# Three of the seven group stores issued behind the last load of the mask instead of between the loads

## The chip, the cores and the metric

The kernel runs on one core of a Trainium2 chip, in one launch. The metric is the device time of that launch in microseconds (us), lower is better. Runs of this kernel agree within some tenths of a microsecond.

## What is computed

There are 32 samples of 32 tokens with 512 features (`x`), one 512 x 512 mask of int32 per sample, a coefficient per sample, one dense layer `W`, `bias`, and a table of sixteen 32 x 32 matrices from which each sample picks one.

```
x1  = x + einsum('bsi,oi->bso', x, W) + bias + coeff[b] * einsum('bsi,bio->bso', x, 2*mask - 1)
out = x1 + einsum('bct,bcd->bdt', x1, weights[condition])
```

All is float32, the mask int32. The masks are 32 MB and are used once; everything else that is read is about 3 MB, and the output is 2 MB.

## The kernel before

**Tiling.** The 32 samples are eight groups (`g`, 0 to 7) of four (`j`, 0 to 3). A group has 4 x 32 = 128 output rows, so one group of the output is a tile of 128 x 512 float32, 256 KB. One sample's mask is a tile of 128 x 2048 int32, 1 MB. The masks go through eight slots (`raw`, SLOTS = 8), the masks converted to float go through eight others (`sgn`).

**One sample.** SyncE (SP) starts the transfer of the mask, `load_mask` (L134 to L138). VectorE (DVE) turns it into (2*mask - 1)*coeff, `convert` (L282), and counts the semaphore `signs` up. TensorE (PE) multiplies the sample by `W` plus identity (L386), then by the converted mask (L391), into one bank of PSUM. ScalarE (ACT) copies the bank to `x1` (L210).

**One group.** When four samples are in `x1`, PE applies the chosen 32 x 32 matrices (`second_stage`, L406), DVE adds the bias (`finish`, L300), writes the group to `y[:, g, :]` and counts `y_ready` up. `y` has a place for each group, so no store ever has to be done before something else can be written. DVE's program is written out by hand: `finish(g)` and then the four converts of group g + 2, and so on.

**The end.** The last two masks come in six pieces (`PIECES`: 512, 512, 512, 256, 128 and 128 KB), converted by DVE (L290) and ACT (L217) in turns. The last group is stored in three parts, behind waits of their own: 96 rows (192 KB) and 32 rows of the left half (32 KB) from SP (L161, L163), 32 rows of the right half (32 KB) from ACT (L236).

**What orders the transfers.** Except for four small inputs and that last part, SP issues every transfer, all on one queue and in the order of its program; where an instruction of SP waits, all that follow it wait too. A mask load from the ninth on waits for `signs`, that is for its slot's last user to be converted. A store of a group, `store(g)` (L140 to L142), waits for `y_ready`. In the kernel before SP's program reads:

```
for b in range(B - 2):
    load_mask(b)
    ...
    g = (b - 2 * SLOTS - BG + 1) // BG
    if b % BG == BG - 1 and 0 <= g < EARLY:
        store(g)
```

With SLOTS = 8, BG = 4 and EARLY = 3 this puts `store(0)` behind the load of sample 19, `store(1)` behind that of sample 23 and `store(2)` behind that of sample 27. Groups 3 to 6 are stored behind the six pieces, and the last group behind those. Samples are counted from 0.

Of the kernel before, what the change touches and what calls it, by code (L numbers as in the profile page):

```python
# [14 lines left out]
def cond_resid_kernel(  # L15
# [20 lines left out]
    BG = P // S  # L36
    G = B // BG
    SLOTS = 2 * BG
    EARLY = 3
    LAST = G - 1  # L40
    HALF = D // 2

# [10 lines left out]
    with ExitStack() as ctx:  # L53
# [79 lines left out]
        @block.sync  # L133
        def _(sp):  # L134
            def load_mask(b):
                if b >= SLOTS:
                    sp.wait_ge(signs, b - SLOTS + 1)
                sp.dma_start(raw[:, b % SLOTS, :], mask_v[b, :, :]).then_inc(mask_landed[b % SLOTS], 16)  # L138

            def store(g):  # L140
                sp.wait_ge(y_ready, g + 1)
                sp.dma_start(out_v[g, :, :], y[:, g, :]).then_inc(stored, 16)  # L142

            sp.dma_start(w_in, w_v).then_inc(w_landed, 16)
            sp.dma_start(x_in[:, 0, :], x_v[0, :, :]).then_inc(x_landed[0], 16)


            for b in range(B - 2):
                load_mask(b)
                if b == 2:  # L150
                    sp.dma_start(x_in[:, 1, :], x_v[1, :, :]).then_inc(x_landed[1], 16)
                g = (b - 2 * SLOTS - BG + 1) // BG
                if b % BG == BG - 1 and 0 <= g < EARLY:
                    store(g)
            for n, (j, lo, hi) in enumerate(PIECES):
                sp.wait_ge(signs, B - SLOTS - BG + j + 1)
                sp.dma_start(raw[:, BG + j, lo:hi], mask_v[BG * LAST + j, :, lo:hi]).then_inc(piece_landed[n], 16)
            for g in range(EARLY, LAST):
                store(g)
            sp.wait_ge(y_ready, LAST + 1)  # L160
            sp.dma_start(out_v[LAST, 0:P - S, :], y[0:P - S, LAST, :]).then_inc(last_stored, 16)  # L161
            sp.wait_ge(y_ready, LAST + 2)
            sp.dma_start(out_v[LAST, P - S:P, 0:HALF], y[P - S:P, LAST, 0:HALF]).then_inc(last_stored, 16)  # L163
            sp.wait_ge(last_stored, 48)
            sp.wait_ge(stored, 16 * LAST)
# [353 lines left out]
```

## Time and profile before

| | |
|---|---|
| median of 3 runs | 101.75 us (101.72 to 102.26) |
| the profiled execution's own time | 101.78 us |
| its span, first to last instruction | 100.0 us |
| moved by DMA in the span | 38.96 MB, 390 GB/s on average |
| PE, DVE, ACT busy | 84%, 55.5%, 27% of the span |
| TensorE's granted clock | 0.966 of full speed on average |

Durations in the rows are of the profiled execution; microseconds in the rows are counted from the start of its span. The time is 1.78 us longer than the span; that part lies before the first and behind the last instruction of the program.

### The profile page before, as it was taken

Reading aid. Unit: us, or ns where it says so; the run is one execution under the profiler, and the core shown is the slowest. Engines: PE = TensorE matmul, PEld = TensorE weight load, DVE = VectorE, ACT = ScalarE, POOL = GpSimd, SP = SyncE. Lnnn points to the kernel's source line nnn. Section 1 sums busy time; section 2 is a strip of 40 time slices with the busy share of each in tenths; the row PEclk is TensorE's granted clock in tenths of the full one; section 3 lists DMA queues with packets and bytes.
Section 4 is the critical chain, followed back from the end, with each engine's and each line's share of the span. In section 5 each row is a group of like instructions: output and inputs, shape, how many; then the busy total and the mean of one; then the engine's idle time right before and its main releaser. Section 6 shows DMA issues by size and latency. Waiting matters only on the chain.

```text
span 100.0 us, 1603 instructions
## 1 busy us (share of the span) xinstructions
PE 84.0 (84%) x678; PEld 30.9 (31%) x678; DVE 55.5 (55%) x61; ACT 27.2 (27%) x44; POOL 4.0 (4%) x8
## 2 busy tenths in 40 slices
PE   0069969999999999999999999759875987779970
PEld 0068941312273355223332232102110221122420
DVE  2023479247059903998558555855575555555761
ACT  1302342200362330224223322222222222227730
POOL 3000000006600000000000000000000000000000
PEclk9999999855899999999999999999999999999999
DMA  2999999999999999999999999999999999999833
GB/s 39 390 352 419 419 423 426 426 426 419 410 423 426 419 423 419 416 416 426 419 419 419 416 423 415 441 423 419 402 433 419 419 422 420 418 410 388 305 129 105
DMA packets 6876, 38.96 MB, mean 390 GB/s; under 512 B 805, under 2 KB 1125, under 8 KB 2646
## 3 DMA queue, kind: packets, MB, share of 16 engines
q1 hardware_dynamic: 6784, 38.77, 94.9%
q8 instruction: 5, 0.08, 0.3%
q10 hardware_dynamic: 86, 0.10, 0.3%
q14 instruction: 1, 0.01, 0.0%
HBM read 36.77 MB, written 2.10 MB: 389 GB/s over the span
## 4 chain that ended last, share of the span: by engine, by line
DMA 43%; PE 41%; DVE 10%; issue 3%; DVEq 1%
DMA raw<-in_mask_Bx4096x_ik_dram 38%; PE acc L391 11%; PE acc L386 10%; DVE sgn L282 8%; DMA x<-in_L_cond_W_dram 5%; PE gat L433 4%; PE mix L406 3%; PE acc L347 2%; PE acc L350 2%; PE gat L456 2%; PE mix L365 2%; PE acc L365 1%; PE acc L348 1%; DVE y L300 1%; PE mix L423 1%
## 5 line engine op out<-in xcount | busy, mean ns | idle before, releaser
L282 DVE TENSOR_SCALAR sgn<-raw,twice_c,minus_c 128x2048 f32<-128x2048 int32 x30 | 39.5, 1340 | 18.0 <-DMA raw<-in_mask_Bx4096x_ik_dram 16.8
L391 PE MATMUL acc<-sgn,xT 128*32 128x512 f32 (+1 forms) x256 | 34.4, 604 | 6.1 <-DVE sgn L282 6.1
L386 PE MATMUL acc<-wT,xT 128*32 128x512 f32 (+1 forms) x256 | 34.3, 612 | 0.9 <-DVE xT L270 0.9
L210 ACT ACTIVATE x<-acc 128x512 f32<-128x512 f32 x31 | 18.5, 597 | 53.6 <-PE acc L391 53.5
L391 PEld LDWEIGHTS acc<-sgn,xT 128*32 128x32 f32 x256 | 7.5, 112 | 29.3 <-DVE sgn L282 18.4
L386 PEld LDWEIGHTS acc<-wT,xT 128*32 128x32 f32 x256 | 8.2, 113 | 20.7 <-issue 20.6
L406 PE MATMUL mix<-x,w2r 128*32 128x512 f32 x62 | 8.4, 594 | 0.0
L347 PE MATMUL acc<-ident,x 128*128 128x128 f32 x8 | 2.7, 429 | 5.9 <-DMA x<-in_L_cond_W_dram 5.9
L300 DVE SCALAR_TENSOR_TENSOR y<-bias_all,w2r,mix 128x512 f32<-128x512 f32 (+1 forms) x8 | 5.9, 742 | 1.9 <-PE mix L406 1.9
L179 POOL TENSOR_TENSOR w2r<-w,ident_c 128x1024 f32<-128x1024 f32 x1 | 3.2, 3200 | 21.9 <-DVE w L295 21.9
L347 PEld LDWEIGHTS acc<-ident,x 128*128 128x128 f32 x8 | 2.2, 323 | 5.9 <-issue 5.9
L433 PE MATMUL gat<-x,onehot 16*128 16x512 f32 x4 | 3.7, 1049 | 0.0
L295 DVE STREAM_TRANSPOSE w<-gat 128x512 f32<-128x512 f32 x2 | 1.9, 1027 | 3.1 <-PE gat L433 3.1
L290 DVE TENSOR_SCALAR sgn<-raw,twice_c,minus_c 128x512 f32<-128x512 int32 (+2 forms) x4 | 2.3, 580 | 1.8 <-PE acc L391 1.2
L257 DVE COPY wT<-acc 128x512 f32<-128x512 f32 x2 | 1.4, 692 | 3.3 <-PE acc L350 1.8
L217 ACT ACTIVATE sgn<-raw,minus_c,twice_c 128x1024 f32<-128x1024 int32 (+2 forms) x3 | 2.7, 886 | 1.4 <-DMA raw<-in_mask_Bx4096x_ik_dram 1.4
L406 PEld LDWEIGHTS mix<-x,w2r 128*32 128x32 f32 x62 | 1.9, 110 | 3.6 <-issue 3.6
L193 ACT ACTIVATE wT<-acc 128x512 f32<-128x512 f32 x2 | 1.2, 597 | 6.7 <-PE acc L350 6.7
L270 DVE COPY xT<-gat 128x512 f32<-128x512 f32 x1 | 0.7, 691 | 4.0 <-PE gat L365 4.0
L246 DVE TENSOR_SCALAR wrap<-cond_row 1x32 f32<-1x32 int32 x1 | 0.2, 170 | 4.9 <-DMA bias_row<-in_L_cond_b_dram 4.9
L350 PE MATMUL acc<-ident,x 128*128 128x128 f32 x12 | 2.7, 350 | 0.0
L350 PEld LDWEIGHTS acc<-ident,x 128*128 128x128 f32 x12 | 2.2, 218 | 0.1
(46 smaller groups left out, 34.0 us busy)
## 6 DMA issues: line engine op xcount, KB each, us to landing
raw<-in_mask_Bx4096x_ik_dram SPq DMA_DIRECT2D x30, 1024.0 KB, 19.1
sgn<-in_x_dram SPq DMA_DIRECT2D x2, 1024.0 KB, 11.7
out_dram<-y SPq DMA_DIRECT2D x7, 256.0 KB, 13.0
raw<-in_mask_Bx4096x_ik_dram SPq DMA_DIRECT2D x3, 512.0 KB, 18.6
x<-in_L_cond_W_dram SPq DMA_DIRECT2D x1, 1024.0 KB, 5.0
raw<-in_mask_Bx4096x_ik_dram SPq DMA_DIRECT2D x1, 256.0 KB, 18.8
raw<-in_mask_Bx4096x_ik_dram SPq DMA_DIRECT2D x2, 128.0 KB, 18.3
out_dram<-y SPq DMA_DIRECT2D x1, 192.0 KB, 2.1
```

The lines of the kernel that those rows point to most:

```text
L179: nc.gpsimd.tensor_tensor(w2r[:, :, 0:BG * C].rearrange("p g (b d) -> p g b d", b=BG), w2[:, :, :].rearrange("p (g b) d -> p g b d", b=BG) ...
L210: nc.scalar.activation(x1[:, b % SLOTS, :], acc[j][:, :], ACT.Copy).then_inc(x1_ready, 1)
L217: nc.scalar.activation(sgn[:, BG + j, lo:hi], raw[:, BG + j, lo:hi], ACT.Identity, bias=minus_c[:, b:b + 1], scale=twice_c[:, b:b + 1]).th ...
L282: nc.vector.tensor_scalar(sgn[:, b % SLOTS, :], raw[:, b % SLOTS, :], twice_c[:, b:b + 1], minus_c[:, b:b + 1], ALU.mult, ALU.add).then_in ...
L300: nc.vector.scalar_tensor_tensor(y[p0:p1, g, lo:hi], bias_all[p0:p1, lo:hi], w2r[p0:p1, g, BG * C:BG * C + 1], bank, ALU.mult, ALU.add).th ...
L347: nc.tensor.matmul(to, block_w, ident[:, :], start=True, stop=False)
L350: last = nc.tensor.transpose(to, block_w, ident[:, :])
L365: last = nc.tensor.transpose(xtr[n][t][:, :].rearrange("p (i r) -> p r i", r=T)[:, r, :], x_in[:, n, D * r:D * r + D].rearrange("p (a t) - ...
L386: nc.tensor.matmul(bank[S * t:S * t + S, 0:w], x_of(g, j, t), wT[:, D * t + lo:D * t + lo + w], start=True, stop=False)
L391: return nc.tensor.matmul(bank[S * t:S * t + S, 0:w], x_of(g, j, t), sgn[:, slot, D * t + lo:D * t + lo + w], start=False, stop=True)
L406: return nc.tensor.matmul(bank[S * j:S * j + S, 0:w], w2r[:, g, C * j:C * j + C], x1[:, (BG * g + j) % SLOTS, lo:lo + w], start=True, stop ...
L433: last = nc.tensor.matmul(gat[n][:, :], onehot[:, :, :].rearrange("n t b -> n (t b)"), cw.rearrange("n (c d) -> n d c", c=C)[:, n * NCOND: ...
```

## The change

SP's program no longer has stores between the loads. It issues the 30 mask loads, the six pieces, and then `store(0)` to `store(6)` in order. The constant `EARLY` is gone. No transfer, no wait and no instruction of another engine is added or taken away, and sizes are the same.

```diff
-    EARLY = 3
...
             for b in range(B - 2):
                 load_mask(b)
                 if b == 2:
                     sp.dma_start(x_in[:, 1, :], x_v[1, :, :]).then_inc(x_landed[1], 16)
-                g = (b - 2 * SLOTS - BG + 1) // BG
-                if b % BG == BG - 1 and 0 <= g < EARLY:
-                    store(g)
             for n, (j, lo, hi) in enumerate(PIECES):
                 sp.wait_ge(signs, B - SLOTS - BG + j + 1)
                 sp.dma_start(raw[:, BG + j, lo:hi], mask_v[BG * LAST + j, :, lo:hi]).then_inc(piece_landed[n], 16)
-            for g in range(EARLY, LAST):
+
+            for g in range(LAST):
                 store(g)
```

The two places where the order of SP's instructions differs lie between the ninth mask load and the end of SP's program. Before (`raw<-` rows are mask loads, `out_dram<-y` rows are stores, xN is the count of equal instructions in a row):

```order
6 L138 DMA raw<-in_mask_Bx4096x_ik_dram 128x2048 [waits signs] x12
7 L142 DMA out_dram<-y 128x512 [waits y_ready]
8 L138 DMA raw<-in_mask_Bx4096x_ik_dram 128x2048 [waits signs] x4
9 L142 DMA out_dram<-y 128x512 [waits y_ready]
10 L138 DMA raw<-in_mask_Bx4096x_ik_dram 128x2048 [waits signs] x4
11 L142 DMA out_dram<-y 128x512 [waits y_ready]
12 L138 DMA raw<-in_mask_Bx4096x_ik_dram 128x2048 [waits signs] x2
13 L157 DMA raw<-in_mask_Bx4096x_ik_dram 128x1024 [waits signs] x3
14 L157 DMA raw<-in_mask_Bx4096x_ik_dram 128x512 [waits signs]
15 L157 DMA raw<-in_mask_Bx4096x_ik_dram 128x256 [waits signs] x2
16 L142 DMA out_dram<-y 128x512 [waits y_ready] x4
```

The rows 7, 9 and 11 are `store(0)`, `store(1)` and `store(2)`. Behind them stand 10, 6 and 2 whole masks, and the six pieces.

The same stretch of SP's program with the change (its line numbers are lower, since lines were taken out):

```order
6 L137 DMA raw<-in_mask_Bx4096x_ik_dram 128x2048 [waits signs] x22
7 L151 DMA raw<-in_mask_Bx4096x_ik_dram 128x1024 [waits signs] x3
8 L151 DMA raw<-in_mask_Bx4096x_ik_dram 128x512 [waits signs]
9 L151 DMA raw<-in_mask_Bx4096x_ik_dram 128x256 [waits signs] x2
10 L141 DMA out_dram<-y 128x512 [waits y_ready] x7
11 L156 DMA out_dram<-y 96x512 [waits y_ready]
12 L158 DMA out_dram<-y 32x256 [waits y_ready]
```

All 22 loads stand together, and seven stores in place of four follow the pieces. The three moved stores now stand ahead of `store(3)` to `store(6)` and of the last group's parts.

## Rows read from the trace of the kernel before

**Rows 1.** The page: DMA's busy tenths in 40 slices, and GB/s moved.
```profile
DMA  2999999999999999999999999999999999999833
GB/s 39 390 352 419 419 423 426 426 426 419 410 423 426 419 423 419 416 416 426 419 419 419 416 423 415 441 423 419 402 433 419 419 422 420 418 410 388 305 129 105
```

**Rows 2.** The chain of waits from 62 us: start us, us, what; then DMA issues to landing.
```profile
67.00 19.67 DMA raw<-in_mask_Bx4096x_ik_dram
86.67 0.02 issue
86.69 1.36 DVE sgn L282
...
88.09 1.07 PE acc L391 x8
...
95.49 0.78 PE mix L406 x4
...
raw<-in_mask_Bx4096x_ik_dram SPq DMA_DIRECT2D x30, 1024.0 KB, 19.1
```

**Rows 3.** DVE's timeline from 62 us: start, us, line, [idle before <-releaser].
```profile
62.51 1.35 DVE L282 TENSOR_SCALAR sgn<-raw,twice_c,minus_c 128x2048 f32<-128x2048 int32 x1 [1.12 <-DMA raw<-in_mask_Bx4096x_ik_dram]
...
65.62 1.34 DVE L282 TENSOR_SCALAR sgn<-raw,twice_c,minus_c 128x2048 f32<-128x2048 int32 x1 [1.11 <-DMA raw<-in_mask_Bx4096x_ik_dram]
...
73.05 1.35 DVE L282 TENSOR_SCALAR sgn<-raw,twice_c,minus_c 128x2048 f32<-128x2048 int32 x1 [1.11 <-DMA raw<-in_mask_Bx4096x_ik_dram]
...
76.14 1.35 DVE L282 TENSOR_SCALAR sgn<-raw,twice_c,minus_c 128x2048 f32<-128x2048 int32 x1 [1.09 <-DMA raw<-in_mask_Bx4096x_ik_dram]
...
83.58 1.35 DVE L282 TENSOR_SCALAR sgn<-raw,twice_c,minus_c 128x2048 f32<-128x2048 int32 x1 [1.11 <-DMA raw<-in_mask_Bx4096x_ik_dram]
...
86.69 1.35 DVE L282 TENSOR_SCALAR sgn<-raw,twice_c,minus_c 128x2048 f32<-128x2048 int32 x1 [1.11 <-DMA raw<-in_mask_Bx4096x_ik_dram]
```

**Rows 4.** DVE's timeline from 91 us, same columns.
```profile
93.03 1.68 DVE L290 TENSOR_SCALAR sgn<-raw,twice_c,minus_c 128x512 f32<-128x512 int32 x3 [0.45 <-DMA raw<-in_mask_Bx4096x_ik_dram]
94.63 0.74 DVE L300 SCALAR_TENSOR_TENSOR y<-bias_all,w2r,mix 128x512 f32<-128x512 f32 x1
```

**Rows 5.** Timeline from 80 us, DMA issues of SP and ACT.
```profile
76.05 4.90 SPq L157 DMA_DIRECT2D raw<-in_mask_Bx4096x_ik_dram  x1
...
81.00 14.73 SPq L142 DMA_DIRECT2D out_dram<-y  x4
...
97.07 0.35 SPq L161 DMA_DIRECT2D out_dram<-y  x1
...
98.00 0.34 ACTq L236 DMA_DIRECT2D out_dram<-y  x1
```

**Rows 6.** Stores of L142 (issue ns min/median/max, start us) and time to landing.
```profile
L142 SPq DMA_DIRECT2D out_dram<-y x7: 332/432/2137, 45.6 to 95.4; - x7
...
L142 SPq DMA_DIRECT2D out_dram<-y x1: 915/915/915, 85.6 to 85.6; - x1
...
DMA to landing us min/median/max: 10.6/10.6/10.6
...
L142 SPq DMA_DIRECT2D out_dram<-y x1: 332/332/332, 95.4 to 95.4; - x1
...
DMA to landing us min/median/max: 2.0/2.0/2.0
```

**Rows 7.** The last two SP stores and ACT's last one, time to landing.
```profile
out_dram<-y SPq DMA_DIRECT2D x1, 192.0 KB, 2.1
...
out_dram<-y SPq DMA_DIRECT2D x1, 32.0 KB, 1.8
out_dram<-y ACTq DMA_DIRECT2D x1, 32.0 KB, 1.6
```

**Rows 8.** Busy time by stretch: us, engines (xcount), PEclk, DMA share, GB/s.
```profile
60.00:70.00 10.00, 8.28 (x76) 2.02 (x72) 6.04 (x5) 2.39 (x4) 0.00 (x0) 1.00 1.02 424
...
80.00:90.00 10.00, 7.79 (x72) 2.02 (x72) 5.49 (x5) 2.39 (x4) 0.00 (x0) 1.00 1.01 417
...
94.30:96.20 1.90, 1.89 (x27) 1.02 (x25) 1.07 (x2) 1.46 (x4) 0.00 (x0) 1.00 0.23 89
96.20:99.60 3.40, 0.74 (x7) 0.20 (x2) 1.64 (x3) 0.00 (x0) 0.00 (x0) 1.00 0.47 154
```

**Rows 9.** DMA in 92 to 100 us: GB/s in 40 slices of 0.2 us.
```profile
GB/s 369 379 358 384 348 415 364 405 389 384 287 184 164 133 164 113 102 61 21 0 0 307 399 369 236 0 0 0 0 133 256 225 297 174 149 77 0 0 0 0
```

**Rows 10.** SP's own waits: in total, times, longest us.
```profile
SPq L142 <- DVE y L300: 10.6, 5, 8.9
```

## The prediction

> **What bounds the kernel now.** I read the page's slices first. From the fourth slice to the 36th the DMA engines are busy throughout and move 402 to 441 GB/s; only the last four slices fall off, to 388, 305, 129 and 105 [rows 1]. By stretch it is the same: DMA's share is 1.0 and the rate 417 to 424 GB/s, while PE works 7.8 to 8.3 us out of 10 and DVE 5.5 to 6.0 [rows 8]. Then the chain of waits: from 67 us back it consists of mask transfers, each 19.67 us from issue to landing, though 1 MB at 420 GB/s is 2.5 us of work; the median over 30 loads is 19.1 us [rows 2]. So some eight masks lie in the queue at any time, and a load lands when all that was issued ahead of it has been moved, whenever SP issues it. The third view is DVE's timeline: each convert starts right after its mask has landed, after about 1.1 us of idling [rows 3]. The middle of the kernel is paced by the one queue of transfers, and its order is the order of SP's program.
>
> The end is another matter. From the convert at 86.69 us the chain holds no transfer of a mask: DVE 1.36 us, then PE from 88.09 us until 96.3 us [rows 2]. DVE converts the last pieces between 93.03 and 94.71 us [rows 4], so the last pieces are only just there in time. Behind this the last group is finished, and ACT issues its last part at 98.00 us [rows 5]; 1.6 us later it has landed [rows 7], at 99.6 us, and the span of 100.0 us closes 0.4 us after that. In this last stretch the DMA engines are mostly idle: a share of 0.23 from 94.3 to 96.2 us and 0.47 from there to 99.6 us [rows 8].
>
> **The change part by part.** *The three stores leave the middle.* Three loads in a row without a store take 73.05 - 65.62 = 7.43 us, so 2.48 us each, and 83.58 - 76.14 = 7.44 us gives 2.48 us again [rows 3]. Where a store stood between two loads the distance is 3.11, 3.09 and 3.11 us (62.51 to 65.62, 73.05 to 76.14, 83.58 to 86.69) [rows 3]. A store between loads thus costs 0.63, 0.61 and 0.63 us, together 1.87 us. The size agrees: 256 KB at 420 GB/s is 0.62 us. The mask of sample 28 and all behind it, the pieces too, land 1.87 us earlier.
>
> A different price for the same term: the Trainium skill, in "DMA: Bandwidth & Descriptors", section "Where 436 GB/s comes from", holds that for transfers between HBM and SBUF the HBM side limits a core at about 358 GB/s. By that figure a store would be worth an estimated 0.73 us, three 2.2 us, and the time would be about 99.6 us. The trace disagrees, with 417 to 424 GB/s over whole stretches [rows 8]; I keep the measured distances.
>
> *Does the compute follow?* What starts the last chain is the mask of sample 28, landed at 86.67 us [rows 2]; with the change it lands at 84.80 us. Between 80 and 90 us, with the present spacing, PE works 7.79 us of 10 and DVE 5.49 us [rows 8]. Without the stores four masks come in 9.92 us instead of 10.55; scaled so, PE needs 8.2 us of it. Both have room, and PE is free when sample 28 arrives. From there all is the same instructions with the same durations, since the pieces are 1.87 us earlier as well. So ACT's last issue moves from 98.00 to 96.13 us.
>
> *SP.* Nothing is issued between the loads any more, which takes three issues of 0.43 us away; as the loads wait some 17 us in the queue, this is worth nothing. Behind the pieces SP must issue six stores instead of three before `store(6)`. SP is held there when much is queued: 4.90 us for the last piece [rows 5], and up to 2.14 us for a store [rows 6]. If the last piece's issue ended at 80.95 us as now and every one of six stores took the longest value, SP would be through at 93.8 us. `store(6)` waits for group 6, which is finished at 94.63 + 0.74 = 95.37 us [rows 4], and 1.87 us earlier with the change: 93.5 us. So SP is at most 0.3 us late there, and the queue is still full then. The waits of `store(0)` to `store(5)` on `y_ready` are over long before. Of SP's 10.6 us in such waits, 8.9 us are the one for group 6 [rows 10], which stays. Nothing but stores stands behind them.
>
> *The stores come back at the end.* This is the term that has to be checked against the gain. Now the loads run out at about 94.3 us, where the rate falls from 384 to 184 GB/s [rows 9]. `store(3)` to `store(5)` are issued behind them, and `store(5)` lands at 85.6 + 10.6 = 96.2 us [rows 6], so the queue needs (96.2 - 94.3)/3 = 0.64 us for each. With the change the loads run out at 94.3 - 1.87 = 92.4 us and six stores follow: 92.4 + 6 x 0.64 = 96.2 us, the same moment as now. Then `store(6)`, waiting in the queue since 93.5 us: 96.9 us. Then 192 KB and twice 32 KB, together the size of one more store: 97.5 us. The path through the compute gives the last landing at 96.13 + 1.6 = 97.7 us. The later of the two decides, so the compute path still sets the end, with only 0.2 us to spare. The three stores go into the idle time of the DMA engines at the end.
>
> *The price of a store in an unmixed run of stores* is what the trace doesn't show: now at most three follow the loads. Its lower bound is 0.61 us, the cheapest of the three between loads [rows 3]. Above, `store(6)`, which runs alone, occupies four slices of 0.2 us (307, 399, 369 and 236 GB/s) [rows 9], 0.8 us; and the last group's three parts, also 256 KB, spread over seven slices (133 to 77 GB/s) [rows 9], 1.4 us, though they are issued apart. I take 0.64, because those are stores of the same kind that lay in the queue ahead of their turn.
>
> **The sum.** 101.78 - 1.87 = 99.9 us against the profiled execution, whose span would be 98.1 us. The median of the runs before is 0.03 us lower than the profiled execution, so the same forecast stands for the median: **99.9 us**, 1.8% less.
>
> **Rivals.**
> 1. *The queue of stores sets the end.* Eight stores' worth lies behind the loads: the end of the queue is 92.4 + 8 x s. With s = 0.8 us, as `store(6)` alone, that is 98.8 us, a span of 99.2 and a time of 101.0 us; with s = 0.7, 100.2 us. For it: the margin is 0.2 us, so any price above 0.66 shows. Against it: 0.61 to 0.64 in six places.
> 2. *The last stores land later because others are in flight.* ACT's part takes 1.6 us now and SP's 192 KB take 2.1 [rows 7], both with an otherwise empty queue. If the last part took 2.1 us, the end would be 98.2 us and the time 100.4 us. For it: with the change it is issued at 96.13 us, when the queue isn't empty. Against it: it is small, and on a queue of its own. The Trainium skill has a rule to this effect, in "DMA: Bandwidth & Descriptors", section "Latency and other measured facts": HBM access latency is 0.2 us on average and 2 us under high load, and it dominates the fixed cost of a transfer. No row here shows a small store beside a full queue.
> 3. *No gain.* If the loads were paced by something other than the queue, say their slots, taking stores out would move nothing: 101.75 us. Against it stand the 19.67 us of waiting in the queue [rows 2] and the three distances that are longer exactly where a store stands [rows 3]; for it nothing but that the stores' cost could come back as other gaps.
> 4. *Slower.* A run of stores alone drains at the poor rate of the present end. The share of 0.23 and the 89 GB/s while stores alone are left [rows 8] can be read so. It decides from 92.4 + 8 x s = 99.6, so s = 0.9 us; at 1.1 us, between the 0.8 and the 1.4 of [rows 9], the queue ends at 101.2 us, the span at 101.6 and the time is 103.4 us. Against it: at 89 GB/s three stores would take 8.8 us, and the third had landed 1.9 us after the loads ran out, so most of their bytes were moved before, by engines that were done with their loads.
>
> **How the numbers follow.** Forecast 0.70 (99.6 to 100.2); rival 1 0.10; rival 2 0.09; rival 3 0.05; rival 4 0.06. A measurement of this kernel tells about 0.5% or 0.5 us from no change. Faster by more than that: the first three, 0.89; the same: 0.05; slower: 0.06. The range is 99.5 to 100.9 us: below, a little under the sum; above, the upper end of rival 1 but for its last tenth. That leaves out rivals 3 and 4 and the very edge, less than 2 in 10.
>
> **What would show it.** Right: DVE's converts of the masks from sample 20 on start 2.48 us apart without exception, and the one now at 86.69 us starts near 84.8; the last DMA issue of ACT is near 96.1 us; the DMA rate stays near 400 GB/s until about 94 and has no pause between 96 and 97.5 us; ACT's part lands some 1.6 us after its issue. Rival 1: the chain of waits ends in `store(6)` or SP's parts, landing later than ACT's. Rival 2: ACT's own landing takes 2 us or more. Rival 3: distances of 3.1 us remain. Rival 4: stores less than 300 GB/s on from 92.4 us. A mask of sample 28 that lands by much less than 1.87 us earlier makes the first term wrong.

## The result, and the profile after

| | before | changed |
|---|---|---|
| median | 101.81 us (4 runs, 101.72 to 102.26) | 100.19 us (4 runs, 100.07 to 100.22) |
| profiled execution, its span | 101.78 us, 100.0 us | 100.22 us, 98.4 us |
| DMA over the span | 390 GB/s | 396 GB/s |

The ratio is 0.9836, with a 95% interval of 0.9818 to 0.9854: 1.6 us faster, against a forecast of 99.9 us with a range of 99.5 to 100.9 and a gain of 1.87 us. What is missing, 0.2 to 0.3 us, lies almost wholly at the end: of the forecast's 1.87 us, 1.83 are there at ACT's last issue and 1.61 at its landing.

The page's slices of the changed kernel, DMA's busy tenths and GB/s:

```profile
DMA  2999999999999999999999999999999999999974
GB/s 40 390 377 400 416 426 426 420 420 423 426 413 420 423 426 420 416 423 416 423 420 420 420 416 420 423 426 426 410 416 420 426 423 420 400 416 383 399 286 126
```

Beside [rows 1] the middle looks the same. The last slices differ: 399, 286 and 126 GB/s where there were 305, 129 and 105. Bytes have moved from the middle to the end.

DVE's timeline, the converts that answer to [rows 3] (start us, us, line, [idle before <-releaser]):

```profile
62.48 1.35 DVE L277 TENSOR_SCALAR sgn<-raw,twice_c,minus_c 128x2048 f32<-128x2048 int32 x1 [1.14 <-DMA raw<-in_mask_Bx4096x_ik_dram]
...
64.98 1.35 DVE L277 TENSOR_SCALAR sgn<-raw,twice_c,minus_c 128x2048 f32<-128x2048 int32 x1 [0.49 <-DMA raw<-in_mask_Bx4096x_ik_dram]
...
74.89 1.35 DVE L277 TENSOR_SCALAR sgn<-raw,twice_c,minus_c 128x2048 f32<-128x2048 int32 x1 [0.44 <-DMA raw<-in_mask_Bx4096x_ik_dram]
...
82.34 1.35 DVE L277 TENSOR_SCALAR sgn<-raw,twice_c,minus_c 128x2048 f32<-128x2048 int32 x1 [1.15 <-PE acc L386]
...
84.83 1.35 DVE L277 TENSOR_SCALAR sgn<-raw,twice_c,minus_c 128x2048 f32<-128x2048 int32 x1 [0.49 <-DMA raw<-in_mask_Bx4096x_ik_dram]
```

The first starts within 0.03 us of where it did before. The next comes 2.50 us later, not 3.11. From 64.98 to 84.83 us there are eight intervals of 2.48 us and no longer one. The convert of sample 28 starts at 84.83 instead of 86.69 us: 1.86 us earlier, 1.83 of them gained since the first line. DVE finishes a group in the interval ahead of it, as before; its idle time there is down from 1.11 to 0.49 us, by the 0.62 us of the store.

The end, from the timeline (the third row of DVE's three is the last piece; SP's and ACT's issues answer to [rows 5]):

```profile
91.21 1.67 DVE L285 TENSOR_SCALAR sgn<-raw,twice_c,minus_c 128x512 f32<-128x512 int32 x3 [0.49 <-DMA raw<-in_mask_Bx4096x_ik_dram]
...
95.24 0.35 SPq L156 DMA_DIRECT2D out_dram<-y  x1
...
96.17 0.34 ACTq L231 DMA_DIRECT2D out_dram<-y  x1
```

ACT's last issue is at 96.17 us; 96.13 were forecast. What came after it was not as forecast. These are the landing times of the same stores as in [rows 7], from the DMA issues of the changed kernel:

```profile
out_dram<-y SPq DMA_DIRECT2D x1, 192.0 KB, 2.1
...
out_dram<-y SPq DMA_DIRECT2D x1, 32.0 KB, 1.8
out_dram<-y ACTq DMA_DIRECT2D x1, 32.0 KB, 1.8
```

and these the stretches from the landing of the last piece on (columns as in [rows 8]):

```profile
92.44:94.30 1.86, 1.82 (x26) 1.00 (x24) 1.07 (x2) 1.50 (x4) 0.00 (x0) 1.00 1.00 384
94.30:96.20 1.90, 0.81 (x7) 0.22 (x2) 1.64 (x3) 0.01 (x1) 0.00 (x0) 1.00 0.67 247
96.20:98.00 1.80, 0.00 (x0) 0.00 (x0) 0.00 (x0) 0.00 (x0) 0.00 (x0) 1.00 0.46 139
```

The DMA engines now store at a share of 1.00 where before they were still loading, and the idle time of before, a share of 0.23 from 94.3 us on [rows 8], is filled to 0.67. ACT's part took 1.8 us instead of 1.6 and landed at 98.0 us.

### The profile page after: what moved, and what is told of

Its sections match the earlier page's. It is cut to its first block, busy times and chain, and to the rows that moved or that the text cites. A ratio compares the mean times of both kernels' runs of the same rounds, so it can differ in the third digit from the quotient of the medians.

```text
span 98.4 us, 1603 instructions
## 1 busy us (share of the span) xinstructions
PE 85.7 (87%) x678; PEld 33.1 (34%) x678; DVE 55.3 (56%) x61; ACT 27.2 (28%) x44; POOL 4.0 (4%) x8
## 4 chain that ended last, share of the span: by engine, by line
PE 44%; DMA 40%; DVE 11%; issue 2%; DVEq 1%
DMA raw<-in_mask_Bx4096x_ik_dram 35%; PE acc L386 11%; PE acc L381 10%; DVE sgn L277 9%; DMA x<-in_L_cond_W_dram 5%; PE gat L428 4%; PE acc L345 3%; PE mix L401 3%; PE acc L342 2%; PE mix L360 2%; PE gat L451 2%; PE acc L360 2%; PE acc L343 2%; DVE y L295 2%; PE mix L418 1%
## 5 line engine op out<-in xcount | busy, mean ns | idle before, releaser
L342 PE MATMUL acc<-ident,x 128*128 128x128 f32 x8 | 2.8, 447 | 5.8 <-DMA x<-in_L_cond_W_dram 5.8
L345 PE MATMUL acc<-ident,x 128*128 128x128 f32 x12 | 3.4, 423 | 0.0
L343 PE MATMUL acc<-ident 128*128 128x128 f32 x8 | 2.5, 417 | 0.0
## 6 DMA issues: line engine op xcount, KB each, us to landing
raw<-in_mask_Bx4096x_ik_dram SPq DMA_DIRECT2D x1, 256.0 KB, 17.6
```

Of the source, the lines that this page charges most:

```text
L342: nc.tensor.matmul(to, block_w, ident[:, :], start=True, stop=False)
L343: last = nc.tensor.matmul(to, ident[:, :], ident[:, :], start=False, stop=True)
L345: last = nc.tensor.transpose(to, block_w, ident[:, :])
```

## Experiments

Twelve kernels ran beside the kernel before, one of them the changed kernel once more. The medians of the kernel before on their chips were 101.71 to 101.75 us.

**Own semaphores.** `store(0)` to `store(6)` share one semaphore and the last three parts another, so the landing that the trace shows for one of them can be that of its neighbour. Here `store(5)`, `store(6)` and the last three parts have their own:

```
-sp.dma_start(out_v[LAST, 0:P - S, :], y[0:P - S, LAST, :]).then_inc(last_stored, 16)
+sp.dma_start(out_v[LAST, 0:P - S, :], y[0:P - S, LAST, :]).then_inc(own_stored[2], 16)
...
+for n in range(5):
+    sp.wait_ge(own_stored[n], 16)
```

> The changed kernel, but store(5), store(6) and the last group's three parts count up a semaphore each, so that each one's own landing is seen. Time as the changed kernel, 100.2 us. Theory A (ACT's last part takes longer because other stores are in flight): it is the last to land, near 98.0 us, 1.8 us after its issue, and SP's 192 KB and 32 KB have landed by 97.6. Theory B (SP's queue of stores ends last, on its slowest engine): SP's 192 KB or 32 KB land last, near 98.0 us, and ACT's part lands earlier, 1.6 us after its issue.

Measured: 100.10 us (2 runs). The stores of this kernel, line by line (`store(4)` and `store(5)`, `store(6)`, SP's 192 KB, SP's 32 KB, ACT's 32 KB), issue in ns and start in us, then time to landing:

```profile
L141 SPq DMA_DIRECT2D out_dram<-y x2: 822/936/1051, 86.0 to 87.1; - x2
DMA to landing us min/median/max: 8.9/9.1/9.3
...
L141 SPq DMA_DIRECT2D out_dram<-y x1: 332/332/332, 93.4 to 93.4; - x1
DMA to landing us min/median/max: 3.3/3.3/3.3
...
L156 SPq DMA_DIRECT2D out_dram<-y x1: 347/347/347, 95.0 to 95.0; - x1
DMA to landing us min/median/max: 2.3/2.3/2.3
...
L158 SPq DMA_DIRECT2D out_dram<-y x1: 325/325/325, 95.6 to 95.6; - x1
DMA to landing us min/median/max: 2.0/2.0/2.0
...
L232 ACTq DMA_DIRECT2D out_dram<-y x1: 341/341/341, 96.0 to 96.0; - x1
DMA to landing us min/median/max: 1.8/1.8/1.8
```

Start and landing time added, the landings are 96.0 (`store(5)`), 96.7, 97.3, 97.5 and 97.7 us. ACT's part is the last, as theory A had it, though 0.3 us earlier in the span than expected. But SP's come in the order of their queue, 0.65 to 0.68 us apart for 256 and 192 KB, which is theory B's pace. This run alone doesn't part the two; the runs with more stores, below, show what a longer queue does.

**Stores left out.** Three, then six stores left out, with own semaphores, and three left out with the two semaphores of the changed kernel:

```
-for g in range(LAST):
+for g in range(3, LAST):
     store(g)
```

With six left out the range is `range(LAST - 1, LAST)`.

> As the run with own semaphores, but store(0) to store(2) are left out altogether (three of eight groups of the output aren't written). Both theories: the masks land as in the changed kernel (sample 28 at 84.8 us), ACT's last issue at 96.2 us. Whatever comes from the stores at the end goes away: last landing 1.6 us after the issue, at 97.8 us, span 98.2, time 99.95 to 100.0 us. If the last part still takes 1.8 us, the extra 0.2 us doesn't come from the moved stores. By a theory in which the moved stores cost nothing at the end, the time equals the changed kernel's.

> As before, but store(0) to store(5) are left out (six of eight groups aren't written). The queue is empty when the last stores are issued. Both theories: time as with three left out, 99.95 to 100.0 us, since the compute then sets the end and the last part lands 1.6 us after its issue. Any further gain would speak for a price of stores 3 to 5 too, beside the last pieces.

> The changed kernel without store(0) to store(2) (three of eight groups aren't written), with the two semaphores of the changed kernel. The run with own semaphores had four more waits at the end and its span closed 0.52 us after the last landing instead of 0.39. If the queue of stores at the end costs the changed kernel some 0.2 us (last part landing 1.83 us after its issue instead of 1.6), this one takes 99.9 to 99.95 us where the changed kernel takes 100.1. If the queue at the end costs nothing, both take the same, 100.1.

Measured: 100.07 us with three and 100.12 us with six left out, a little above the 99.95 to 100.0 us expected, so `store(3)` to `store(5)` cost nothing that shows where they stand. Beside the 100.10 us of the run with own semaphores (2 runs), this looks as if the moved stores cost nothing either. With two semaphores it is 99.90 us (4 runs, 99.79 to 99.99), where the changed kernel, run once more on the same chip, took 100.20 us (4 runs, 100.05 to 100.29). That looks like 0.3 us.

The traces show why the two comparisons differ. With three left out, two semaphores (a convert near 55 us, ACT's last issue, its time to landing):

```profile
54.78 1.35 DVE L277 TENSOR_SCALAR sgn<-raw,twice_c,minus_c 128x2048 f32<-128x2048 int32 x1 [0.49 <-DMA raw<-in_mask_Bx4096x_ik_dram]
...
95.99 0.34 ACTq L231 DMA_DIRECT2D out_dram<-y  x1
...
out_dram<-y ACTq DMA_DIRECT2D x1, 32.0 KB, 1.6
```

and the same of the changed kernel's repeat:

```profile
55.01 1.35 DVE L277 TENSOR_SCALAR sgn<-raw,twice_c,minus_c 128x2048 f32<-128x2048 int32 x1 [0.48 <-DMA raw<-in_mask_Bx4096x_ik_dram]
...
96.27 0.34 ACTq L231 DMA_DIRECT2D out_dram<-y  x1
...
out_dram<-y ACTq DMA_DIRECT2D x1, 32.0 KB, 1.7
```

Both programs issue the same transfers until the first store behind the pieces, at 77 us, and yet at 55 us one is already 0.23 us ahead. The stream of loads as a whole stands some tenths earlier or later from one execution to another: in the fourteen traces this convert, of sample 16, starts between 54.60 and 55.26 us, though the masks loaded up to there are the same. That isn't the doing of the stores at the end. What the stores can change is the part from ACT's last issue to the end of the span: 2.01 us with three left out, 2.11 us in the repeat and 2.22 us in the first trace of the changed kernel. With own semaphores it is 2.10 us with three left out and 2.27 us with none; there the execution with three left out had its last piece converted 0.17 us later (92.86 against 92.68 us), which cancelled the difference. So the moved stores do cost something where they now stand, 0.1 to 0.2 us by these traces; the medians give 0.3 us in one pair and 0.03 us in the other. And 99.9 us is the forecast's figure, for an end at which the compute alone decides; that it is met so exactly is in part luck, by the early stream.

> The changed kernel itself, beside the others on their chip: 100.1 to 100.2 us. Last part lands 1.75 to 1.85 us after its issue.

**One and two between loads.** `EARLY = 1` and `EARLY = 2` in the kernel before.

> The kernel before with EARLY = 1: only store(0) stands between loads, store(1) and store(2) are behind the pieces. If each store between loads costs its 0.62 us of queue: one gap of 3.1 us between converts, sample 28 at 85.4 us, ACT's last issue at 96.8 us, last landing 98.4 to 98.6, time 100.55 to 100.8 us. If the end of SP's queue set the end of the changed kernel (it ended at the same moment in both cases), the time would be 100.2 us, no worse than with none between.

> The kernel before with EARLY = 2: store(0) and store(1) between loads, store(2) behind the pieces. With 0.62 us for each store between loads and an end that the compute sets: 101.1 to 101.15 us, half-way between the kernel before (101.75) and one between (100.49). Two gaps of 3.1 us, sample 28 at 86.0 us.

Measured: 100.49 us with one and 101.24 us with two between, up to 0.1 us outside what was expected, so the series from three to none is 101.7, 101.24, 100.49 and 100.2 us. The steps are 0.5, 0.75 and 0.3 us. The distances between converts give them evenly. DVE's converts with two between:

```profile
62.56 1.35 DVE L282 TENSOR_SCALAR sgn<-raw,twice_c,minus_c 128x2048 f32<-128x2048 int32 x1 [1.12 <-DMA raw<-in_mask_Bx4096x_ik_dram]
65.66 1.34 DVE L282 TENSOR_SCALAR sgn<-raw,twice_c,minus_c 128x2048 f32<-128x2048 int32 x1 [1.10 <-DMA raw<-in_mask_Bx4096x_ik_dram]
...
73.08 1.35 DVE L282 TENSOR_SCALAR sgn<-raw,twice_c,minus_c 128x2048 f32<-128x2048 int32 x1 [1.10 <-DMA raw<-in_mask_Bx4096x_ik_dram]
76.19 1.34 DVE L282 TENSOR_SCALAR sgn<-raw,twice_c,minus_c 128x2048 f32<-128x2048 int32 x1 [1.10 <-DMA raw<-in_mask_Bx4096x_ik_dram]
...
83.64 1.35 DVE L282 TENSOR_SCALAR sgn<-raw,twice_c,minus_c 128x2048 f32<-128x2048 int32 x1 [1.13 <-DMA raw<-in_mask_Bx4096x_ik_dram]
86.11 1.35 DVE L282 TENSOR_SCALAR sgn<-raw,twice_c,minus_c 128x2048 f32<-128x2048 int32 x1 [0.47 <-DMA raw<-in_mask_Bx4096x_ik_dram]
```

Two distances of 3.1 us, where the two stores stand, and the third, 83.64 to 86.11, is back at 2.47 us. With one between, only the first remains:

```profile
62.36 1.35 DVE L282 TENSOR_SCALAR sgn<-raw,twice_c,minus_c 128x2048 f32<-128x2048 int32 x1 [1.12 <-DMA raw<-in_mask_Bx4096x_ik_dram]
65.47 1.35 DVE L282 TENSOR_SCALAR sgn<-raw,twice_c,minus_c 128x2048 f32<-128x2048 int32 x1 [1.10 <-DMA raw<-in_mask_Bx4096x_ik_dram]
...
85.33 1.35 DVE L282 TENSOR_SCALAR sgn<-raw,twice_c,minus_c 128x2048 f32<-128x2048 int32 x1 [0.48 <-DMA raw<-in_mask_Bx4096x_ik_dram]
```

From the first of these converts to that of sample 28 it is 24.18 us with three between, 23.55 with two, 22.97 with one and 22.35 with none: 0.63, 0.58 and 0.62 us for one store. The times step unevenly for two other reasons. The stream with one between is 0.2 us ahead of that with two at the first convert already (62.36 against 62.56), which makes the middle step large and the last one small. And with one between, ACT's last part still landed in 1.6 us, where with none it took 1.8 us: there the end begins to cost something. "Both end at the same moment, because the queue sets the end" is refuted by 100.49 against 100.2 us.

**The three in a bunch behind load 29.** The stores stand ahead of the six pieces, behind all whole masks:

```
+for g in range(3):
+    store(g)
 for n, (j, lo, hi) in enumerate(PIECES):
     sp.wait_ge(signs, B - SLOTS - BG + j + 1)
...
-for g in range(LAST):
+for g in range(3, LAST):
     store(g)
```

> The three stores in one bunch behind the mask of sample 29 and ahead of the six pieces: samples 20 to 29 land as in the changed kernel (28 at 84.8 us), the pieces as in the kernel before (the last at 94.3). If the last pieces set the end as much as sample 28 does: 101.5 to 101.75 us, hardly less than before. If only sample 28 sets it (PE's unbroken chain from there): the changed kernel's 100.1 to 100.2 us.

Measured: 101.73 us (12 runs), a ratio of 1.0008 (0.9994 to 1.0023) to the kernel before. DVE's timeline, and ACT's last issue:

```profile
84.57 1.34 DVE L279 TENSOR_SCALAR sgn<-raw,twice_c,minus_c 128x2048 f32<-128x2048 int32 x1 [0.49 <-DMA raw<-in_mask_Bx4096x_ik_dram]
...
92.75 1.67 DVE L287 TENSOR_SCALAR sgn<-raw,twice_c,minus_c 128x512 f32<-128x512 int32 x3 [0.49 <-DMA raw<-in_mask_Bx4096x_ik_dram]
...
97.71 0.34 ACTq L233 DMA_DIRECT2D out_dram<-y  x1
```

Sample 28 comes as early as in the changed kernel, and nothing is won, since the pieces come late. From the end of the last piece's convert to ACT's last issue it is 97.71 - (92.75 + 1.67) = 3.29 us. Before it is 98.00 - (93.03 + 1.68) = 3.29 us [rows 4, 5], in the changed kernel 96.17 - (91.21 + 1.67) = 3.29 us. From the convert of sample 28 to that issue it is 11.31 us before, 11.34 in the changed kernel and 13.14 here. So what sets the end is the last piece of mask, not sample 28.

**Early stores on ACT's queue.** SP's order is that of the changed kernel without `store(0)` to `store(2)`, which ACT issues in the middle:

```
 for b in range(3, B - 3):
     evacuate(b)
+    g = (b - 12) // BG
+    if b % BG == 0 and 0 <= g < 3:
+        act.wait_ge(y_ready, g + 1)
+        act.dma_start(out_v[g, :, :], y[:, g, :]).then_inc(stored, 16)
```

> store(0) to store(2) are issued by ACT, on its queue, behind its copies of samples 12, 16 and 20; SP's order is that of the changed kernel. If what counts is the bytes moved ahead of the last loads, whatever the queue: sample 28 lands at 86.7 us as before and the time is 101.7 us; the stores land a few us after their issue. If what counts is the place in SP's queue: 99.95 to 100.2 us, as with the stores left out.

Measured: 101.79 us (10 runs), ratio 0.9998 (0.9985 to 1.0011). The stores' own row, and DVE's converts around the first two of them:

```profile
L224 ACTq DMA_DIRECT2D out_dram<-y x3: 339/368/377, 52.4 to 68.4; - x3
...
DMA to landing us min/median/max: 7.3/7.8/8.3
```

```profile
54.89 1.35 DVE L281 TENSOR_SCALAR sgn<-raw,twice_c,minus_c 128x2048 f32<-128x2048 int32 x1 [0.48 <-DMA raw<-in_mask_Bx4096x_ik_dram]
...
57.62 1.34 DVE L281 TENSOR_SCALAR sgn<-raw,twice_c,minus_c 128x2048 f32<-128x2048 int32 x1 [1.38 <-DMA raw<-in_mask_Bx4096x_ik_dram]
60.45 1.35 DVE L281 TENSOR_SCALAR sgn<-raw,twice_c,minus_c 128x2048 f32<-128x2048 int32 x1 [1.48 <-DMA raw<-in_mask_Bx4096x_ik_dram]
62.94 1.35 DVE L281 TENSOR_SCALAR sgn<-raw,twice_c,minus_c 128x2048 f32<-128x2048 int32 x1 [1.15 <-DMA raw<-in_mask_Bx4096x_ik_dram]
...
65.83 1.35 DVE L281 TENSOR_SCALAR sgn<-raw,twice_c,minus_c 128x2048 f32<-128x2048 int32 x1 [0.89 <-DMA raw<-in_mask_Bx4096x_ik_dram]
68.50 1.35 DVE L281 TENSOR_SCALAR sgn<-raw,twice_c,minus_c 128x2048 f32<-128x2048 int32 x1 [1.32 <-DMA raw<-in_mask_Bx4096x_ik_dram]
```

There is no distance of 3.1 us any more; instead two intervals together, 54.89 to 60.45 and 62.94 to 68.50, are 5.56 us long where twice 2.48 is 4.96. A store on the other queue takes the same 0.6 us from the loads, spread over two of them. It isn't SP's order as such that costs, but every byte moved ahead of the last load. The store itself lands 7.3 to 8.3 us after its issue, not 17.6 to 20 as between the loads of the kernel before.

**More stores at the end.** One, then three groups more, to spare memory, between `store(5)` and `store(6)`:

```
+spare = nc.dram_tensor("spare_dram", (3, P, D), F32).ap()
...
-for g in range(LAST):
+for g in range(LAST - 1):
     store(g)
+for g in range(1):
+    sp.dma_start(spare[g, :, :], y[:, g, :]).then_inc(stored, 16)
+store(LAST - 1)
```

With three more the second range is `range(3)`. SP's last wait counts the added stores too.

> The changed kernel with one store more (group 0 once more, to a spare 256 KB of HBM) between store(5) and store(6). If the queue has 0.2 us to spare at the end: 0.4 to 0.6 us more than the changed kernel, 100.5 to 100.75 us. If the compute sets the end with room: no more than 0.1 us.

> The same with three stores more (groups 0 to 2 once more, to spare HBM). The queue then sets the end, and the difference to one more is the price of two stores in a bunch of stores: 1.25 to 1.3 us at 0.62 to 0.64 us each, so 101.8 to 102.0 us, last landing near 99.7. At 0.8 us each it would be 1.6.

Measured: 100.69 us with one more (0.5 us above the changed kernel, as expected), 101.84 us with three more; the medians differ by 1.15 us, a little less than the 1.25 to 1.3 expected, and the last landings by the 1.3. ACT's last issue and its time to landing, with one more and then with three more:

```profile
96.13 0.34 ACTq L236 DMA_DIRECT2D out_dram<-y  x1
...
out_dram<-y ACTq DMA_DIRECT2D x1, 32.0 KB, 2.2
```

```profile
96.15 0.34 ACTq L236 DMA_DIRECT2D out_dram<-y  x1
...
out_dram<-y ACTq DMA_DIRECT2D x1, 32.0 KB, 3.5
```

The compute is untouched (96.13 and 96.15 us), and the last landing moves from 98.0 to 98.3 and 99.6 us. From one more to three more it is 1.3 us for two stores, 0.65 us each. From none more to one more it is less, 0.3 us at the last landing. So the rate of a bunch of stores is that of stores between loads, and with one store more the queue sets the end outright. Going back from there by 0.65 us for one store, the queue of the changed kernel ends at about 97.7 us, and the compute path at 96.17 + 1.6 = 97.8 us. They end together, and ACT's part lands 0.2 us behind both.

**Less compute in front of the last pieces.** PE computes the product of sample 29 with W ahead of its wait for sample 28:

```
+pe.wait_ge(x1_ready, BG * LAST - BG + 2)
+linear(LAST, 0, acc[0], 0, D)
+linear(LAST, 1, acc[1], 0, D)
+signed_part(LAST, 0)
+second_stage(LAST - 1)
+signed_part(LAST, 1)
```

`linear` is a sample's product with W; `signed_part` is its wait for `signs` and its product with the converted mask.

> The changed kernel, with the four products of sample 29 with W moved ahead of PE's wait for the converted mask of sample 28, where PE idles 0.57 us; 0.86 us of work leave the unbroken chain behind sample 28. If PE's chain sets the end: up to 0.5 us less, but the last pieces land when they did, which leaves some 0.2 to 0.3 us, and the queue of stores ends at 97.5 to 98.0 us. If the queue sets the end too, nothing is gained: 100.1 us; otherwise 99.8 to 99.9 us.

Measured: 100.18 us (6 runs, 99.96 to 100.6), no different from the changed kernel, so of the two outcomes expected it is the one without a gain. PE's timeline:

```profile
86.56 1.04 PE L386 MATMUL acc<-sgn,xT 128*32 128x512 f32 x8
87.42 1.04 PE L401 MATMUL mix<-x,w2r 128*32 128x512 f32 x8
88.94 1.06 PE L386 MATMUL acc<-sgn,xT 128*32 128x512 f32 x8 [0.47 <-DVE sgn L277]
```

The chain behind sample 28 is broken now, PE waits 0.47 us for sample 29, and ACT's last issue comes 96.39 - (91.38 + 1.73) = 3.28 us after the last piece's convert, as ever, and lands 1.9 us later. This confirms what the bunch behind load 29 showed: work taken out of the chain behind sample 28 gives nothing, since that chain isn't what sets the last issue. Nothing among the twelve beats the changed kernel beyond the scatter with the whole output written.

## Why the prediction was right

**The three stores leave the middle: right.** 1.87 us forecast, 1.86 us at the convert of sample 28, of which 1.83 us between the converts at 62.5 us and of sample 28. Left out altogether, they give 99.90 us beside a sum of 99.9, in part by the luck of an early stream.

**The price by the Trainium skill against the price from the rows: the rows.** The estimate of 0.73 us for a store, by the Trainium skill, "DMA: Bandwidth & Descriptors", "Where 436 GB/s comes from", would have given 99.6 us, and 2.2 us at sample 28. Distances of 3.1 against 2.48 us in the kernels with two and with one between, and 5.56 against 4.96 us on ACT's queue, say 0.6.

**The compute follows: right in size, with a reason that was only half.** The prediction named sample 28 as what starts the last chain, since the chain of waits does, and gave the pieces as "only just there in time". Had the stores been moved to behind load 29 only, that reading would have promised the full gain, and the measured gain is nil. The last piece decides, by a constant 3.29 us.

**SP: right.** Six stores stood in the queue before `store(6)`, the last of them issued by 88.2 us (87.36 + 0.82), against the bound of 93.8.

**The stores come back at the end: the one term that was off.** The step was "the compute path still sets the end, with only 0.2 us to spare", with a cost of nothing. The price of a store in a bunch was right: 0.64 forecast, 0.65 measured. What failed is taking the later of two ends when both lie within 0.2 us, and with it the 1.6 us from issue to landing, carried over from an end with fewer stores. ACT's part landed 1.83 us after its issue (1.73 in the repeat, 1.89 with the early product). Of the 0.26 us that the profiled execution's landing is short of the forecast gain, 0.22 are this. By all traces together the term is 0.1 to 0.3 us instead of nothing. The margin itself was read about right, 0.2 us forecast and 0.1 worked out from the runs with more stores (97.7 against 97.8 us). This is the start of rival 1 and what rival 2 described, at a quarter to a half of the 0.5 us that it allowed. With nine and eleven stores' worth at the end, the bytes ahead hold the last part up, by 0.65 us a store. Whether the eighth does it in the same way or by slower receipts wasn't parted and stays open.

**Rivals 3 and 4 did not happen.** The gaps are gone, and stores alone move 384 GB/s while the queue is full. The 89 GB/s in [rows 8] was a queue running out, as the prediction's own argument against rival 4 had it.

The rule of the Trainium skill named at rival 2 ("DMA: Bandwidth & Descriptors", "Latency and other measured facts": HBM access latency 0.2 us on average and 2 us at high load) goes the same way as ACT's 1.6 us with five to seven stores' worth behind the loads and 1.8, 2.2 and 3.5 us with eight, nine and eleven. But the last step, 1.3 us for two stores, follows their bytes, which needs no such rule.

## What to carry to other kernels

When one saturated stream of loads paces a kernel as here, each store issued ahead of the last load delays all that depends on that load by its own transfer time, on either of the two queues tried; behind the last load it is free as long as the queue drains before the last result is ready. Count both ends: here seven stores' worth fit under the compute's tail for nothing, the eighth costs 0.1 to 0.3 us, the ninth 0.3 to 0.5, and each of the next two 0.65 at the last landing. And when two kernels differ by a few tenths of a microsecond, compare a point ahead of the change first: here the stream of loads stood 0.2 us apart there in the two traces first compared. Check, too, which load the tail hangs on by delaying one of two, since a chain of waits names only one of two near-equal paths.

## What the runs showed that was not expected

- A 256 KB store on ACT's queue lands 7.3 to 8.3 us after its issue while SP's queue is full, against 2.0 us on a nearly empty queue [rows 6] and 17.6 to 20 us behind the loads on SP's queue. A queue of its own shortens the wait to less than half, and doesn't make it short. The cost to the loads is the same.
- More semaphore waits at the end of SP's program close the span later: 0.52 us after the last landing with four more waits (two traces, own semaphores and three left out), 0.47 with two more (one trace, six left out), 0.39 in the other eleven.
- SP's instruction that issues a transfer took 5.36 us for `store(2)` in the changed kernel's repeat, more than the distance of two masks (2 x 2.48 us). The next instruction of SP starts only behind it. Here that is a store, which has to wait in the queue anyway.
